# Eight router columns carried through the value and output products, in place of the third norm's transposes and logit products

## The edit

The logits are linear in the rows of x after the cross residual, up to the norm: with centred router weights, logits = rstd * (x @ centred) + bias. The change carries x @ centred as eight more columns. The products of the self attention's values, and the folded output matrix of the cross attention, get columns for the router's weights; so the tiles x, v, x1, x1b and the row are 264 columns wide instead of 256, and so are the residual additions. VectorE takes the reciprocal of the first norm's factor (`deviation`), and ScalarE scales the columns that stand for x itself by it. The third norm on ScalarE, its transposes, its copy and the logit products of TensorE are gone; VectorE makes the logits from the eight columns of the row with the third norm's factor. The value and output products of a pair's second sequence go to other banks of PSUM, with waits to match. Ahead of the steps the router's weights are centred and multiplied with the value and output weights, which are loaded in two more arrangements.

```diff
 C_RSTD, C_SHIFT, C_PROB, C_ID, ROW = D, D + 1, D + 2, D + 3, D + 4
+DX = E + D
+VX = P + 2 * E
 NTOK = B * T
...
         ps_k = bank[2][:, 0:HALF * GT].rearrange("p (c n) -> p c n", c=HALF)
-        ps_v = bank[3][0:T, :].rearrange("t (g d) -> t g d", g=G)
-        ps_y = ps_v
+        value_at = ((3, 0), (5, GT))
+        ps_v = [bank[n][0:T, a:a + P + VX] for n, a in value_at]
+        ps_vd = [bank[n][0:T, a:a + 2 * VX].rearrange("t (c n) -> t c n", c=HALF)[:, :, 0:P] for n, a in value_at]
+        ps_y = [bank[n][0:T, a:a + DX] for n, a in value_at]
         ps_s = bank[4][0:T, 0:GT].rearrange("t (g k) -> t g k", g=G)
         ps_pT = bank[4][0:T, GT:2 * GT].rearrange("t (g k) -> t g k", g=G)
-        ps_lg = bank[4][0:T, 2 * GT:2 * GT + G * E].rearrange("t (g e) -> t g e", g=G)
-        ps_rk = bank[4][0:T, 2 * GT + G * E:2 * GT + 2 * G * E].rearrange("t (g e) -> t g e", g=G)
-        ps_tot = bank[4][0:T, 2 * GT + 2 * G * E:2 * GT + 2 * G * E + E]
+        ps_rk = bank[4][0:T, 2 * GT:2 * GT + G * E].rearrange("t (g e) -> t g e", g=G)
+        ps_tot = bank[4][0:T, 2 * GT + G * E:2 * GT + G * E + E]
+        ps_mean = bank[4][:, 0:E]
+        ps_vr = bank[4][:, 0:HALF * E].rearrange("p (c e) -> p c e", c=HALF)
+        ps_wor = bank[7][:, 0:HALF * E].rearrange("p (c e) -> p c e", c=HALF)
+        ps_wvo = [bank[n][:, 0:DX] for n in (7, 6)]
+        ps_bvo = bank[5][0:T, 2 * E:2 * E + DX]
         ps_qt = [bank[n][:, 0:GT].rearrange("p (g t) -> p g t", g=G) for n in (5, 0)]
...
         ps_xpT = [bank[6 + g][:, 0:ST * T].rearrange("p (n t) -> p n t", n=ST) for g in range(G)]
-        ps_o = bank[6][0:T, :].rearrange("t (g d) -> t g d", g=G)
+        ps_o = [bank[6 + g][0:T, 0:DX] for g in range(G)]
...
                     sp.dma_start(cst[:, 0:K_COS], consts[:, 0:K_COS]).then_inc(l_ident, 16)
+                    sp.dma_start(wrt[:, :], w_router).then_inc(l_router, 16)
                     sp.dma_start(cst[:, K_COS:], consts[:, K_COS:]).then_inc(l_cst, 16)
+                    sp.dma_start(wval[:, :, :].rearrange("p c m -> p (c m)"), w_value).then_inc(l_value, 16)
                 if isinstance(s, int) and s == -2:
                     sp.dma_start(wfold[:, :, :, :].rearrange("p a c m -> p (a c m)"), w_fold).then_inc(l_fold, 16)
+                    sp.dma_start(wout[:, :, :].rearrange("p c m -> p (c m)"), w_out).then_inc(l_out, 16)
                     sp.dma_start(bfold[:, :], b_fold).then_inc(l_bfold, 16)
-                if isinstance(s, int) and s == -1:
-                    sp.dma_start(wrt[:, :], w_router).then_inc(l_router, 16)
                 if isinstance(s, int) and s == 0:
...
             def first_v(p):
                 wait(pe, d_x1, p)
...
                 for g in range(G):
+                    if g == 1:
+                        wait(pe, a_qt, (p - 1) * HALF + 1)
                     for c in range(HALF):
-                        m = pe.matmul(ps_v[:, g, c * P:(c + 1) * P], h1T_sum[:, c, g], wself[:, 2, c],
-                                      start=True, stop=True)
+                        m = pe.matmul(ps_v[g][:, c * P:c * P + VX], h1T_sum[:, c, g], wvx[:, c],
+                                      start=(c == 0), stop=(c == HALF - 1), skip_group_check=True)
                 m.then_inc(pe_v, 1)
...
                 wait(pe, d_min1, p * G)
-                wait(pe, d_lg, p - 2)
                 for g in range(G):
...
                 for g in range(G):
-                    m = pe.matmul(ps_y[:, g], p1T[:, g], v[:, g], start=True, stop=True)
+                    m = pe.matmul(ps_y[g], p1T[:, g], v[:, g], start=True, stop=True)
                 m.then_inc(pe_y, 1)
...
                 wait(pe, a_h2, p + 1)
-                wait(pe, a_h3T, p - 1)
+                if live(p + 1):
+                    wait(pe, d_h1T, p + 2)
                 for c in range(HALF):
...
             def cross_z(p, slot):
+                wait(pe, d_x1, min(p + 2, NP) if isinstance(p, int) else p + 2)
                 for c in range(HALF):
...
                 for g in range(G):
-                    m = products(ps_o[:, g], [([z[:, c, g] for z in zT], [w[:, c] for w in wvo]) for c in range(HALF)])
+                    m = products(ps_o[g], [([z[:, c, g] for z in zT], [w[:, c] for w in wvo]) for c in range(HALF)])
                 m.then_inc(pe_o, 1)
-            def router_transposes(p):
-                wait(pe, a_h3, p + 1)
-                if live(p + 3):
-                    wait(pe, d_h1T, p + 4)
-                else:
-                    wait(pe, a_qt, min(p + 2, NP) * HALF)
-                for c in range(HALF):
-                    for g in range(G):
-                        m = pe.transpose(ps_T[:, c, g], h3[:, g, c * P:(c + 1) * P], ident[0:T, 0:T])
-                m.then_inc(pe_h3T, 1)
-            def router_logits(p):
-                wait(pe, a_h3T, p + 1)
-                if live(p + 2):
-                    wait(pe, a_pT, p + 3)
-                else:
-                    wait(pe, d_base, p + 1)
-                for g in range(G):
-                    for c in range(HALF):
-                        m = pe.matmul(ps_lg[:, g], h3T[:, c, g], wrt[:, c * E:(c + 1) * E],
-                                      start=(c == 0), stop=(c == HALF - 1))
-                m.then_inc(pe_lg, 1)
...
                     for e in range(HALF):
-                        m = pe.matmul(bank[6 + n][:, c * D:(c + 1) * D], wfold[:, 2 * n, e, c * P:(c + 1) * P],
-                                      wfold[:, 2 * n + 1, e, :], start=(e == 0), stop=(e == HALF - 1))
+                        if n == 0:
+                            out_c, right = bank[6][:, c * D:(c + 1) * D], wfold[:, 1, e, :]
+                        else:
+                            out_c, right = ps_wvo[c], wox[:, e, :]
+                        m = pe.matmul(out_c, wfold[:, 2 * n, e, c * P:(c + 1) * P], right,
+                                      start=(e == 0), stop=(e == HALF - 1))
                 m.then_inc(pe_fold, 1)
+            def router_mean():
+                pe.wait_ge(l_router, 16)
+                pe.wait_ge(g_const, 3)
+                for e in range(HALF):
+                    m = pe.matmul(ps_mean, avg[:, :], wrt[:, e * E:(e + 1) * E], start=(e == 0), stop=(e == HALF - 1))
+                m.then_inc(pe_mean, 1)
+            def router_values():
+                pe.wait_ge(d_wrc, 1)
+                pe.wait_ge(l_value, 16)
+                for c in range(HALF):
+                    m = pe.matmul(ps_vr[:, c], wvT[:, c], wrc[:, 1, c], start=True, stop=True)
+                m.then_inc(pe_vr, 1)
+            def router_out():
+                pe.wait_ge(l_out, 16)
+                for c in range(HALF):
+                    for e in range(HALF):
+                        m = pe.matmul(ps_wor[:, c], wo[:, e, c * P:(c + 1) * P], wrc[:, 0, e],
+                                      start=(e == 0), stop=(e == HALF - 1))
+                m.then_inc(pe_wor, 1)
...
                 pe.wait_ge(l_bfold, 16)
+                pe.wait_ge(d_x1, 1)
                 for c in range(HALF):
...
                 for e in range(HALF):
-                    m = pe.matmul(bank[5][0:T, D:2 * D], bfold[:, HALF + e * T:HALF + (e + 1) * T],
-                                  wfold[:, 3, e, :], start=(e == 0), stop=(e == HALF - 1))
+                    pe.matmul(ps_bvo, bfold[:, HALF + e * T:HALF + (e + 1) * T], wox[:, e, :], start=(e == 0), stop=False)
+                for e in range(HALF, 2 * HALF):
+                    m = pe.matmul(ps_bvo[:, 0:E], bfold[:, HALF + e * T:HALF + (e + 1) * T], wrc[:, 0, e - HALF],
+                                  start=False, stop=(e == 2 * HALF - 1))
                 m.then_inc(pe_fold, 1)
...
                     if isinstance(s, int) and s == -2:
+                        router_mean()
                         pe.wait_ge(d_self, 1)
...
                     first_product(s + 2, 1)
-                if live(s - 1):
-                    router_transposes(s - 1)
                 if live(s):
                     cross_z(s, k)
-                if live(s - 1):
-                    if isinstance(s, int) and s == 1:
-                        pe.wait_ge(l_router, 16)
-                    if isinstance(s, int) and s == NP:
-                        tile(0, 3, starts)
-                    router_logits(s - 1)
-                    if isinstance(s, int) and s == NP:
-                        tile(0, 4, starts)
-                        tile(0, 5, starts)
+                if isinstance(s, int) and s == NP:
+                    pe.wait_ge(d_x2, NP)
+                    for n in range(3, 6):
+                        tile(0, n, starts)
                 if isinstance(s, int) and s == -1:
+                    pe.wait_ge(d_fold, 1)
+                    pe.wait_ge(a_wor, 1)
                     fold_weights(1)
                     fold_biases()
+                    pe.wait_ge(a_fold, 3)
+                    pe.wait_ge(d_bvo, 1)
```

(158 more changed lines are left out.)

57 lines of the change are left out of this document (26 added, 31 removed).

## The program it belongs to

```python
# x: (32, 112, 256), ctx: (32, 375, 256), 8 experts
x = x + attn(layernorm(x), w_q, w_k, w_v)              # causal, rotated q and k, per-head blocks of weights
x = x + xattn(ctx, ctx, layernorm(x), Wk, Wv, bv, Wq, bq, Wo, bo)
x = x + ffn(layernorm(x), router_w, router_b, expert_w, expert_b)

def ffn(x, router_w, router_b, expert_w, expert_b):
    xt = x.reshape(-1, 256)
    logits = xt @ router_w.T + router_b                # 8 columns
    probs, idx = softmax(logits), argmax(logits)       # one expert for each token
    y = (xt @ expert_w[idx].T + expert_b[idx]) * probs[idx]
    return y.reshape(x.shape)
# layernorm(x) = (x - mean) / sqrt(var + 1e-5), no weights
```

## Where the time went without the edit

| | |
|---|---|
| time, median of 3 runs | 338.82 us (336.73 to 339.88) |
| profiled execution: span | 334.8 us |
| TensorE (PE) busy / weight loads (PEld) | 297.3 us (89%) / 259.4 us (77%) |
| VectorE (DVE) busy | 230.2 us (69%) |
| ScalarE (ACT) busy | 195.8 us (58%) |
| GpSimd (POOL) busy | 219.6 us (66%) |
| shares of the chain that ended last | PE 31%, POOL 21%, issue 19%, DVE 15%, ACT 5%, DMA 4% |
| DMA | 48.08 MB, mean 144 GB/s |

### Profiler output for the unedited kernel

How to read it: one execution, slowest core, us unless ns; L and a number is a source line. 1 busy time by engine, 2 the same in 40 slices (tenths; PEclk the granted TensorE clock), 3 DMA queues, 4 the chain that set the end, 5 groups by cost and what they waited for, 6 DMA issues and landing times.

```text
span 334.8 us, 8196 instructions
## 1 busy us (share of the span) xinstructions
PE 297.3 (89%) x2174; PEld 259.4 (77%) x2175; DVE 230.2 (69%) x837; ACT 195.8 (58%) x556; POOL 219.6 (66%) x414
## 2 busy tenths in 40 slices
PE   0679999999999999999999999999999879698960
PEld 0667879898989889898989898898978657576750
DVE  2446758686878777686868787776775658777770
ACT  2145566748575666667485756666664548276630
POOL 2339466686957777686968677786934427677772
PEclk9999999999999999999999999999999989899995
DMA  7606793443525151533425251515230045466620
GB/s 263 276 1 215 243 421 108 166 135 124 189 79 200 55 186 55 186 80 161 147 108 199 78 190 55 189 56 188 71 146 28 30 111 159 131 198 208 204 89 16
DMA packets 15862, 48.08 MB, mean 144 GB/s; under 512 B 2535, under 2 KB 10855, under 8 KB 13408
## 3 DMA queue, kind: packets, MB, share of 16 engines
q1 hardware_dynamic: 12192, 38.47, 33.3%
q0 software_dynamic: 3504, 8.96, 8.1%
q10 hardware_dynamic: 144, 0.39, 0.3%
HBM read 38.86 MB, written 9.38 MB: 144 GB/s over the span
## 4 chain that ended last, share of the span: by engine, by line
PE 31%; POOL 21%; issue 19%; DVE 15%; ACT 5%; DMA 4%; POOLq 1%; DVEq 1%; SPq 1%; ACTq 0%
PE bank L340 10%; PE bank L503 7%; POOL routed_rows L1094 5%; POOL rs L1059 3%; POOL h1T_sum L1124 3%; PE bank L411 3%; ACT h L603 3%; DVE st L731 3%; POOL row L1059 3%; PE bank L369 2%; POOL nmean L1057 2%; POOL ve L1056 2%; DVE zT_low L750 2%; PE bank L494 2%; DVE row L809 2%
## 5 line engine op out<-in xcount | busy, mean ns | idle before, releaser
L411 PE MATMUL bank<-cx,qt 128*112 128x375 f32 x128 | 45.6, 479 | 0.0
L427 PE MATMUL bank<-xpT,cx 128*128 128x112 f32 x384 | 45.5, 275 | 0.0
L1094 POOL DMA_INDIRECT routed_rows<-row,pos x32 | 32.2, 1005 | 20.1 <-POOL pos L1088 14.2
L1056 POOL TENSOR_SCALAR ve<-mv 112x2 f32<-112x2 f32 x48 | 10.8, 226 | 51.6 <-DVE mv L739 49.4
L427 PEld LDWEIGHTS bank<-xpT,cx 128*128 128x128 f32 x384 | 44.1, 192 | 0.0
L1109 POOL DMA_INDIRECT out<-eo,eid x35 | 34.9, 998 | 12.0 <-issue 7.0
L503 PE MATMUL bank<-wexp,ehT 128*128 x140 | 38.9, 404 | 0.4 <-ACT ehT L629 0.3
L603 ACT ACTIVATE h<-xs,nm,rs 112x256 f32<-112x256 f32 x32 | 17.5, 594 | 25.7 <-POOL nm L1061 25.7
L603 ACT ACTIVATE h<-x,nm,rs 112x256 f32<-112x256 f32 x32 | 17.5, 593 | 25.0 <-POOL nm L1061 25.0
L503 PEld LDWEIGHTS bank<-wexp,ehT 128*128 128x128 f32 x140 | 25.5, 203 | 3.7 <-issue 1.2
L411 PEld LDWEIGHTS bank<-cx,qt 128*112 128x112 f32 x128 | 20.6, 180 | 9.4 <-ACT qt L658 0.3
(11 more groups left out here) (154 smaller groups left out, 925.2 us busy)
## 6 DMA issues: line engine op xcount, KB each, us to landing
cx<-in_ctxs SPq DMA_DIRECT2D x16, 1518.0 KB, 6.4
er_rows<-routed_rows SPq DMA_DIRECT2D x35, 130.0 KB, 2.2
xs<-in_x SPq DMA_DIRECT2D x16, 224.0 KB, 2.6
wexp<-in_w_expert SPq DMA_DIRECT2D x1, 2048.0 KB, 7.7
routed_rows<-padt POOLq DMA_DIRECT2D x2, 520.0 KB, 5.6
wfold<-in_w_fold SPq DMA_DIRECT2D x1, 1024.0 KB, 7.9
bexp<-in_b_expert SPq DMA_DIRECT2D x1, 1024.0 KB, 10.1
cst<-in_consts SPq DMA_DIRECT2D x1, 724.0 KB, 5.5
```

Of the source, the lines that this page charges most:

```text
L411: m = pe.matmul(ps_xs[g], qt[:, c, g], cx[:, slot, g, NAT + c * S:NAT + (c + 1) * S], start=(c == 0), stop=(c == HALF - 1))
L427: m = pe.matmul(ps_z[c][:, g], cx[:, slot, g, n * D + c * P:n * D + (c + 1) * P], xpT[:, g, n], start=(n == 0), stop=(n == ST - 1))
L1094: pool.indirect_dma_start(out=scratch, out_offset=bass.IndirectOffsetOnAxis(ap=pos[:, slot, g:g + 1].bitcast(U32), axis=0), in_=row[:, slo ...
```

## Timing with the edit

New time over old: 1.0153, so slower.

The changed kernel takes 343.68 us (median of 4 runs, 343.22 to 344.03), the kernel before 338.38 us (4 runs, 336.73 to 339.88): a ratio of 1.0153, 95% interval 1.0115 to 1.0192. It is 5.3 us slower, where 338.5 us had been forecast. Timed a second time it took 344.04 us beside 337.85 us, ratio 1.0189 (1.0139 to 1.0240).

The account below looks back on a forecast made before the run. The loop through VectorE, GpSimd and ScalarE, 15.34 us a step, was taken to bind, not TensorE's queue. 338.8 + 1 + 1 - 1.5 = 339.3 us, a little less for steps bound by TensorE: 338.5 us, range 333.5 to 342.5.

Parts of the forecast that it names:

- the term of +1 us for the preparation: Ahead of the steps: about 0.4 MB more loads, small products and a wait for folded biases, +1 us.
- The right alternative: Preparation: longer loads and serial fold of router columns delay first steps 4 to 5 us, 343 us; slower by over 1% 0.14.
- That 1.1 us less work on TensorE gives next to nothing: Steps: router transposes and logit products, 1.10 us a step, leave TensorE, which then waits longer for z.
- 0.8 us off its sum: Steps: a few may still be bound by TensorE's queue, so 338.5 us instead of the summed 339.3 us.
- The loop that binds: Steps: cross output product through VectorE, GpSimd, ScalarE and VectorE's low part of z to the next output product, 15.34 us.
- The wider columns: Steps: 8 more columns add 0.05 us in the output product, about 0.02 us in the residual; +0.07 x 15 = +1 us.
- The end of the kernel: Last steps: 1.1 us leave a stretch chained by TensorE's expert tiles, -1 us; last routing starts sooner, -0.5 us.

## Afterwards

### Why the prediction was wrong

**Main cause.** The change made the preparation ahead of the pipelined steps about 5 us longer: in the profiles the first cross scores, the products that end the preparation, start at 38.37 us (37.64 in a second profile) instead of 32.69. Leaving out the products that fold the router's weights and putting TensorE's two waits for the folded biases back to their old place brought the kernel from 344.04 to 339.78 us, beside 337.85 us for the kernel before, and the first cross scores to 33.94 us. Each of the two alone gave about half: 342.00 and 341.69 us, beside 338.09 us for the kernel before; that is less firm, since the 95% interval of each one's ratio (1.0083 to 1.0155 and 1.0066 to 1.0125) reaches into that of the changed kernel (1.0115 to 1.0192). The 1.9 us left with both edits are about what the steps got longer by, 1.8 us.

**The step that failed** is the term of +1 us for the preparation. It measured +5.0 and +5.7 us in two profiles, and +3.4 to +3.5 us in three profiles of kernels with the same instructions up to there. All five are against a single profile of the kernel before, of its fastest execution, 1.65 us below the median. The term named the right pieces (0.4 MB more to load, some small products, a wait for the folded biases ahead of the first cross transposes) and put one round figure on them, taken from no row. There TensorE has little slack: in the kernel before it was idle 1.55 us behind its first value products, the new products filled that, and from then on they were on the chain. Three pieces make up the size:
- The router's own folding products stand between the other folds and the first self attention scores. Four narrow matmul records ahead of the fold and eight behind it took 0.7 and 1.6 us, and the first scores moved from 17.57 to 20.18 us; the idle 1.55 us behind them took up part of it.
- The wait for the folded biases left TensorE idle 1.53 us. Behind it the granted clock fell to 0.50, the 1.2 GHz level, and the next eight score records took 1.70 us instead of 0.95. In the second profile of the changed kernel the idle 1.53 us are there and the clock stays at 1.00; from the cross transposes to the first cross scores it takes 4.34 us where the first profile has 5.26, so the fall itself costs 0.9 us. With the waits moved back the first cross scores started 1.93 and 1.20 us earlier than in these two profiles.
- TensorE's first matmuls all take about twice their later duration (the products of the self attention's queries start 0.21 us apart, later 0.11). In the kernel before this ended during the first fold, at about 17 us; in two profiles of the changed kernel only at 23.5 us, so that folding products, scores and value products were slow as well, although TensorE had not been idle since 11.66 us. In other executions of the same instructions it ended at 17.5 or 19.8 us, and the first cross scores came 2.2 us earlier at 17.5. Whether the narrow products cause the late moment, or it is chance, isn't shown. The Trainium skill, page TensorE: Matmul & The Clock Gate, section "What's actually happening", says that the moment of the rise depends on where the first matmul falls and varies by ±500 ns from run to run. The traces agree that it varies, but by 6 us, and what they show decides.

**The right alternative was named, with too little weight.** The strongest way to slower was said to be just this, longer loads and the serial fold of the router's columns, 4 to 5 us and 343 us in all; slower by over 1% got 14%. Its second half was right. The longer loads were not it: with the same loads, without the folding and with the two waits in their old place, the first fold ran at 14.34 us, about as before (14.68). That the new wait for the folded biases costs as much as the folding, the alternative did not say.

**That 1.1 us less work on TensorE gives next to nothing** was right. The forecast took 0.8 us off its sum for a few steps that TensorE's queue might still bind; nothing of that showed, every step but the last was longer. The step was 15.30 us before and 15.42 after; idle time in front of the cross transposes and the output products took up what was removed. With products of no use added to TensorE's queue in each step, 1.27 us, the step stayed at 15.41 us. The loop that binds runs from the output product through VectorE, GpSimd and ScalarE back to the low part of z. That the low part of z is on it is shown: delayed on VectorE, the step grew to 15.79 us. That the GpSimd run is part of the loop is read from the chain of waits, and no run changed it.

**The wider columns** were forecast at +0.07 us a step and +1 us in all; +0.11 us a step and +1.8 us over the steps were measured. The time of the twelve output products on the chain grew from 1.67 to 1.72 us, which is the size predicted. Before, steps of about 15.24 and 15.33 us took turns, after, steps of 15.39 and 15.42; so the shorter kind grew most, and why isn't shown. The two additions for the logits on VectorE are not the reason: moved out of that place, the step stayed 15.42 us.

**The end of the kernel** was forecast 1.5 us shorter; from the last output product to the end it was 0.6 us shorter in the profiles. The changed kernel's second profile and those of six edits of it have 65.0 to 67.6 us there, so this isn't a firm number.

### What to carry to other kernels

Ahead of a pipelined loop little is hidden (here 1.55 us on TensorE): price each new product, copy and wait of the preparation in full, at the durations that the first matmuls show and not at those of the steady state, and allow for what the clock can lose behind a new idle stretch (here 0.9 us, in three profiles of five). Work taken from the busiest engine counts only if the chain of waits passes through it; an engine 89% busy gave back nothing here. When a kernel's time spreads by 2 to 3 us, read from the traces in which stretch a difference lies, before crediting it to an edit.

### What the runs showed of the hardware

- The moment at which TensorE's matmuls get fast differed between executions with the same instructions up to there: about 17.5, 19.8 and 23.5 us, with TensorE at work without idle time from about 11.5 us up to that moment in each. The clock row of the profile's page shows the top level through this stretch; only the durations tell (eight records of 8 columns: 1.71 or 0.95 us).
- Behind the idle 1.53 us on TensorE, which follow a stretch of narrow products, the granted clock fell to 0.50 in three of five profiles whose instructions are the same up to there, and stayed at 1.00 in two. Where it fell it cost 0.9 us, and the rise at the start moved by up to 6 us: identical instructions lead to first cross scores anywhere from 36.08 to 38.37 us. Narrow products are not needed for the fall: without the router's folding it came behind idle stretches of 1.44 and 0.44 us, and 12 products and a fold took 1.6 us longer. In the kernel before it did not come behind an idle 1.55 us.
- The same two VectorE additions of 112 x 8 elements took 1.03, 0.62 or 0.36 us by where in the step they stood. In the two slower places GpSimd's operations of 128 x 224 elements (1.28 us each) ran beside them, in the fastest only GpSimd operations of 0.2 us. That these are the reason was not tested.
